# More staging slots, fewer and halved masks ahead, and another order of mixes, queries and block matmuls

## The diff under test

- The space of the four XR2 residual buffers serves as two more staging slots through unit 3. The first four residual loads wait for six mixes instead of four, and each of the next five for a mix of its own.
- Eight masks instead of ten go out in the front, behind tiles 9 to 14 instead of 5 to 14; all eight are halved twice on GpSimd (three before), so that VectorE sums a quarter of each.
- Later masks go out 6 for each 5 units up to a lead of 16 units, instead of 2 for each unit up to a lead of 12.
- The block matmul of the first group stands inside tile 14 of `gen`; those of groups 2, 3, 4, 5 and 6 stand behind output tiles 5, 10, 17, 23 and 31, where they stood behind 6, 12, 20, 28 and 36.
- ScalarE takes all queries before the h of groups 2 and 3. VectorE has units 1, 2 and 3 between the scores and unit 4 ahead of the softmax's sum.

```diff
--- before.py
+++ after.py
@@ -24,20 +24,20 @@
 NOUT = 4 * NS
 NHALF = NU // 8
 NSTG = 6
+NXS = 2
 NLENT = 16
 NXR2 = 4
 NXR = 9
 RING = 20
 EPS = 1e-5
 ISQ32 = float(1.0 / np.sqrt(32.0))
-FIRST_MASKS = 10
-MASK_LEAD = 12
-
-
-MASKS_BEHIND = [0, 0, 0, 0, 0, 1, 1, 1, 1, 1, 1, 1, 1, 1, 1, 0]
+FIRST_MASKS = 8
+MASK_LEAD = 16
+
+
+MASKS_BEHIND = [0, 0, 0, 0, 0, 0, 0, 0, 0, 1, 1, 2, 2, 1, 1, 0]
 HELD_BACK = {10: 3, 12: 5, 22: 6}
-HALVED = 3
-SUMS_IN = [0, 0, 0, 0, 0, 0, 1, 1, 1, 1, 1, 1, 1, 1, 1, 1]
+SUMS_IN = [0, 0, 0, 0, 0, 0, 0, 0, 0, 0, 1, 1, 2, 2, 1, 1]
 ...
@@ -84,12 +84,16 @@
 
 def lent_tile(slot):
 
-    return NT - 1 - (slot - NSTG) // 2
+    return NT - 1 - (slot - NSTG - NXS) // 2
 
 
 def masks_by(u):
 
-    return min(FIRST_MASKS + 2 * max(u - 3, 0), u + MASK_LEAD, NU) if u >= 0 else FIRST_MASKS
+    if u < 2:
+        return FIRST_MASKS
+    if u <= 6:
+        return FIRST_MASKS + (8 * (u - 1) + 2) // 5
+    return min(16 + (6 * (u - 6) + 4) // 5, u + MASK_LEAD, NU)
 
 
 def masks_at(u):
@@ -101,15 +105,17 @@
 
 
     slot_of, use_of, wait_for = {}, {}, {}
-    last = [(-1 - i, None) for i in range(NSTG + NLENT)][::-1]
-    uses = [0] * (NSTG + NLENT)
+    slots = NSTG + NXS + NLENT
+    last = [(-1 - i, None) for i in range(slots)][::-1]
+    uses = [0] * slots
     count = 0
 
-    def put(piece, sem, value, tile=NT):
+    def put(piece, sem, value, tile):
 
         nonlocal count
-        open_to = [b for b in range(NSTG + NLENT) if b < NSTG or tile < lent_tile(b)
-                   or (piece[0] == "x" and tile == lent_tile(b))]
+        open_to = [b for b in range(slots) if b < NSTG or (b < NSTG + NXS and tile <= NT)
+                   or b >= NSTG + NXS and (tile < lent_tile(b)
+                                           or piece[0] == "x" and tile == lent_tile(b))]
         b = min(open_to, key=lambda i: last[i][0])
         uses[b] += 1
         slot_of[piece], use_of[piece], wait_for[piece] = b, uses[b], last[b][1]
@@ -124,10 +130,11 @@
             put(("m", m), "v_mask", m + 1, ti)
             m += 1
     for u in range(NU):
+        tile = NT if u < 4 else NT + 1
         for m in masks_at(u):
-            put(("m", m), "v_mask", m + 1)
-        put(("w", u), "v_mix", u + 1)
-        put(("W", u), "v_mix", u + 1)
+            put(("m", m), "v_mask", m + 1, tile)
+        put(("w", u), "v_mix", u + 1, tile)
+        put(("W", u), "v_mix", u + 1, tile)
     return slot_of, use_of, wait_for
 
 
@@ -136,20 +143,23 @@
 ...
+def mixed_by(step):
+
+    return min(step + 9 + min(step // 2, 3), NU)
 
 
 def blocks_behind(j):
 
-    if j == 6:
-        return 2
-    h, rest = divmod(j + 12, 8)
-    return h if rest == 0 and 3 <= h < NHALF else None
-
-
-def mixed_by(step):
-
-    return min(step + 9 + min(step // 2, 3), NU)
+    for h in range(2, NHALF):
+        summed = next(u for u in range(NU) if masks_by(u) >= 8 * h + 8)
+        at = next(step for step in range(NU) if mixed_by(step) > summed) + 2
+        assert at <= next(step for step in range(NU) if mixed_by(step) > 8 * h)
+        if at == j:
+            return h
+    return None
 
 
 def build_nc():
@@ -196,7 +206,9 @@
         b = SLOT[piece]
         if b < NSTG:
             return STG.ap()[:, b * 1024:(b + 1) * 1024]
-        at = lent_tile(b) * 2048 + (b - NSTG) % 2 * 1024
+        if b < NSTG + NXS:
+            return XR2.ap()[:, (b - NSTG) * 1024:(b - NSTG + 1) * 1024]
+        at = lent_tile(b) * 2048 + (b - NSTG - NXS) % 2 * 1024
         return XN.ap()[:, at:at + 1024]
 
     def xb_words(half):
...
@@ -380,24 +392,16 @@
             normalise(0)
             for i in range(5, 8):
                 qk_load(i)
-            for r in range(1, 4):
+            m = 0
+            for r in range(1, NT):
                 squares(r)
+                for _ in range(SUMS_IN[r]):
+                    halve_mask(m)
+                    m += 1
                 normalise(r)
-            for i in range(0, 2):
-                wh_load(i)
-            for r in range(4, 6):
-                squares(r)
-                normalise(r)
-            halve_mask(0)
-            squares(6)
-            normalise(6)
-            halve_mask(1)
-            squares(7)
-            normalise(7)
-            halve_mask(2)
-            for r in range(8, 16):
-                squares(r)
-                normalise(r)
+                if r == 3:
+                    for i in range(0, 2):
+                        wh_load(i)
             g.wait_ge(S["c_ld"], 48)
             g.tensor_tensor(BIAS.ap()[:, 0:NS], BIAS.ap()[:, 0:NS],
                             BIAS.ap()[:, NS:2 * NS], op=ALU.add).then_inc(S["g_bias"], 1)
@@ -481,20 +485,18 @@
             def res_load(j):
                 a.dma_start(xres(j), xr_d[j]).then_inc(S["xr%d" % (j % NXR)], 16)
 
-            scores_q(11)
-            scores_q(12)
-            scores_q(13)
-            h_out(2)
-            scores_q(14)
-            scores_q(15)
-            h_out(3)
+            for ti in range(11, NT):
+                scores_q(ti)
             a.wait_ge(S["v_sub"], 1)
             a.activation(ex, sc, AF.Exp, bias=0.0, scale=1.0).then_inc(S["a_exp"], 1)
-            a.wait_ge(S["v_mix"], 4)
+            h_out(2)
+            h_out(3)
+            a.wait_ge(S["v_mix"], 6)
             for j in range(NXR2):
                 res_load(j)
             a.wait_ge(S["p_tr"], 2)
             for j in range(NXR2, NXR):
+                a.wait_ge(S["v_mix"], j + 4)
                 res_load(j)
             for j in range(NOUT):
                 a.wait_ge(S["v_ev"], j + 1)
@@ -560,7 +562,7 @@
 
             def mask_sum(m):
                 x = stage(("m", m)).bitcast(I32).rearrange("p (b r) -> p b r", r=32)
-                if m < HALVED:
+                if m < FIRST_MASKS:
                     v.wait_ge(S["g_half"], 2 * m + 2)
                     x = x[:, :, 0:8]
                 else:
@@ -643,17 +645,17 @@
                     m += 1
                 factors(r)
             scores(10)
+            blocks_on(0)
+            mask_w(0)
             turn(NT - 1)
-            blocks_on(0)
             scores(11)
             scores(12)
+            add_w(0)
+            mix(1)
             scores(13)
-            mask_w(0)
-            add_w(0)
-            mask_w(1)
-            add_w(1)
+            mix(2)
             scores(14)
-            mask_w(2)
+            mix(3)
             scores(15)
             sc3 = sc.rearrange("p (t e) -> p t e", e=8)
             ex3 = ex.rearrange("p (t e) -> p t e", e=8)
@@ -662,6 +664,7 @@
             v.wait_ge(S["v_sm"], 1)
             v.tensor_tensor(sc3, sc3, mx_t.broadcast_to((128, 16, 8)), op=ALU.subtract)\
                 .then_inc(S["v_sub"], 1)
+            mix(4)
             v.wait_ge(S["a_exp"], 1)
             v.tensor_reduce(z_t, ex3, axis=AX.X, op=ALU.add).then_inc(S["v_sm"], 1)
             v.wait_ge(S["v_sm"], 2)
@@ -672,14 +675,10 @@
                            [list(zr_t.ap[0]), [1, 16], [0, 8], [0, 16]])
             v.tensor_tensor(wexp.rearrange("p (t e r) -> p t e r", t=16, e=8), ex_b, zr_b,
                             op=ALU.mult).then_inc(S["v_wx"], 1)
-            add_w(2)
-            mask_w(3)
-            add_w(3)
-            mix(4)
+            mix(5)
             gate_h(0)
-            mix(5)
+            mix(6)
             gate_h(1)
-            mix(6)
             mix(7)
             u = 8
             for j in range(NOUT):
@@ -787,10 +786,10 @@
                     for r in JOINED_BEFORE.get((ti, piece), ()):
                         join_stats(r)
                     gen(ti, piece)
-                if ti == 14:
-                    t.wait_ge(S["c_ld"], 48)
-                    t.wait_ge(S["v_rs"], NT)
-                    blocks(0)
+                    if (ti, piece) == (14, 3):
+                        t.wait_ge(S["c_ld"], 48)
+                        t.wait_ge(S["v_rs"], NT)
+                        blocks(0)
                 if end == 8:
                     for _ in range(H_PARTS_BEHIND[ti]):
                         gen_h(n_h // 4, n_h % 4)
```

More of the change, by code:

```diff
@@ L138, in in_own_tile, with blocks_behind @@
     return [s for s in range(4 * r, 4 * r + 4)
-            if SLOT["x", s] >= NSTG and lent_tile(SLOT["x", s]) == r]
-def blocks_behind(j):
-    if j == 6:
-        return 2
-    h, rest = divmod(j + 12, 8)
-    return h if rest == 0 and 3 <= h < NHALF else None
+            if SLOT["x", s] >= NSTG + NXS and lent_tile(SLOT["x", s]) == r]
 def mixed_by(step):
     return min(step + 9 + min(step // 2, 3), NU)
+def blocks_behind(j):
+    for h in range(2, NHALF):
[5 more added lines that the diff above has]
+    return None
 def build_nc():
@@ L282, in build_nc @@
     for name in (
-        ["c_qm", "c_ld"] + ["st%d" % i for i in range(NSTG + NLENT)]
+        ["c_qm", "c_ld"] + ["st%d" % i for i in range(NSTG + NXS + NLENT)]
         + ["qw%d" % i for i in range(8)] + ["hw%d" % i for i in range(2)]
```

## The program it belongs to

```python
xn = layernorm(x)                                   # no scale, no shift
bm = mask.reshape(128, 32, 128, 32).sum(axis=(1, 3)) > 0   # block has any one in it
w  = weight * bm (broadcast over 32 x 32 blocks)
attn = einsum('sk,nk->sn', xn, w) + bias
q, k = xn @ Wq.T, xn @ Wk.T                         # 8 experts x 32
gate = softmax((q * k).sum(32) / sqrt(32))          # over the 8 experts
h    = xn @ A.T                                     # 8 experts x 16
ffn  = xn @ W.T + b + combine(gate, h, Bm)          # combine has rank 128
out  = x + attn + ffn
```

## Where the time went without the edit

| | us |
|---|---|
| median of 3 runs | 1153.6 |
| profiled execution: time | 1154.06 |
| profiled execution: span of its slowest core | 1152.5 |
| spans of the 8 cores | 1143.4 to 1152.5 |
| PE busy | 1075.5 |
| DVE busy | 662.2 |
| ACT busy | 111.2 |
| POOL busy | 85.8 |

### Its profile

How to read it: one execution, slowest core, us unless ns; L and a number is a source line. 1 busy time by engine, 2 the same in 40 slices (tenths; PEclk the granted TensorE clock), 3 DMA queues, 4 the chain that set the end, 5 groups by cost and what they waited for, 6 DMA issues and landing times.

```text
span 1152.5 us, 14591 instructions; the slowest of 8 cores (1143.4 to 1152.5 us)
## 1 busy us (share of the span) xinstructions
PE 1075.5 (93%) x4928; PEld 485.7 (42%) x4928; DVE 662.2 (57%) x781; ACT 111.2 (10%) x196; POOL 85.8 (7%) x105
## 2 busy tenths in 40 slices
PE   0579999976989999999999999999999999999998
PEld 0234444432434444444444444444444444444443
DVE  2466876666766666666656565656565656544211
ACT  3466672100000000000000000000000000000000
POOL 2246542000000000000000000000000000000000
PEclk9879999988999999999999999999999999999999
DMA  8999765599999999999999989899999999965210
GB/s 234 236 297 323 236 205 187 153 337 316 316 320 312 324 320 317 322 317 316 318 315 312 298 294 299 293 292 292 302 291 295 292 302 297 291 225 185 75 43 37
DMA packets 104618, 309.43 MB, mean 268 GB/s; under 512 B 12000, under 2 KB 13152, under 8 KB 104544
## 3 DMA queue, kind: packets, MB, share of 16 engines
q1 hardware_dynamic: 64944, 235.01, 64.1%
q10 hardware_dynamic: 37008, 67.19, 17.9%
q0 software_dynamic: 2592, 6.29, 3.4%
HBM read 281.18 MB, written 33.55 MB: 273 GB/s over the span
## 4 chain that ended last, share of the span: by engine, by line
PE 77%; DMA 12%; DVE 4%; issue 3%; ACT 2%; POOL 1%; SPq 0%; DVEq 0%; ACTq 0%; POOLq 0%
PE PS L765 69%; DMA STG<-mask 6%; PE PS L713 4%; PE PS L779 2%; DMA XN<-xs 2%; PE PS L731 2%; DMA STG<-wf 1%; DMA STG<-xs 1%; DMA WR<-wqk 1%; DVE MS L572 1%; POOL R L354 1%; DVE XN L547 1%; DMA STG<-wa 1%; ACT WH L426 1%; ACT R L440 1%
## 5 line engine op out<-in xcount | busy, mean ns | idle before, releaser
L765 PE MATMUL PS<-XN,WR 128*128 128x512 bf16 x4096 | 911.2, 381 | 5.8 <-DVE WR L604 5.8
L765 PEld LDWEIGHTS PS<-XN,WR 128*128 128x128 bf16 x4096 | 401.9, 98 | 491.9 <-issue 14.9
L604 DVE TENSOR_TENSOR WR<-STG 128x1024 bf16<-128x1024 f32 x128 | 156.9, 1225 | 59.0 <-DMA STG<-wf 48.7
L588 DVE TENSOR_TENSOR STG<-STG,BME 128x1024 f32<-128x1024 f32 x128 | 156.2, 1220 | 43.2 <-DMA STG<-wa 41.8
L572 DVE TENSOR_REDUCE MS<-STG 128x32 bf16<-128x1024 int32 (+1 forms) x122 | 147.1, 1206 | 22.9 <-DMA STG<-mask 22.3
L713 PE MATMUL PS<-WR,XN 128*128 128x512 bf16 x512 | 124.5, 402 | 15.0 <-DVE XN L547 12.9
L621 DVE SCALAR_TENSOR_TENSOR R<-PS,BIAS,R 128x512 f32<-128x512 f32 x70 | 52.4, 749 | 148.5 <-PE PS L779 148.4
L621 DVE SCALAR_TENSOR_TENSOR XR<-PS,BIAS,XR 128x512 f32<-128x512 f32 x58 | 43.4, 749 | 126.1 <-PE PS L779 126.1
L713 PEld LDWEIGHTS PS<-WR,XN 128*128 128x128 bf16 x512 | 52.5, 105 | 80.1 <-issue 29.6
L369 POOL DMA_DIRECT2D R<-BmT x8 | 4.3, 537 | 732.2 <-PE PS L779 703.7
L547 DVE STREAM_TRANSPOSE XN<-R 128x512 f32<-128x512 f32 x64 | 40.6, 684 | 17.9 <-POOL R L354 10.3
(11 more groups left out here) (50 smaller groups left out, 209.6 us busy)
## 6 DMA issues: line engine op xcount, KB each, us to landing
STG<-wa SPq DMA_DIRECT2D x128, 512.0 KB, 6.4
STG<-wf SPq DMA_DIRECT2D x128, 512.0 KB, 7.3
STG<-mask SPq DMA_DIRECT2D x122, 512.0 KB, 8.8
XN<-xs SPq DMA_DIRECT2D x38, 512.0 KB, 15.4
R<-xr ACTq DMA_DIRECT2D x70, 256.0 KB, 7.2
out<-R ACTq DMA_DIRECT2D x70, 256.0 KB, 5.0
XR<-xr ACTq DMA_DIRECT2D x58, 256.0 KB, 6.5
out<-XR ACTq DMA_DIRECT2D x58, 256.0 KB, 4.6
```

The costliest lines, as they stand in the source:

```text
L588: v.tensor_tensor(w4, w4, bass.AP(blk_on.tensor, blk_on.offset, [list(blk_on.ap[0]), [1, 32], [0, 32]]), op=ALU.mult).then_inc(S["v_mul"], 1)
L604: v.tensor_tensor(WR.ap()[:, (u % RING) * 1024:(u % RING + 1) * 1024], stage(("w", u)), stage(("W", u)), op=ALU.add)\
L765: mm = t.matmul(out_bank(j).rearrange("p (t k) -> p t k", t=4), WR.ap()[:, at:at + 128], xn[:, 4 * g:4 * g + 4, 8 * v + b, :], start=(v == ...
```

## A guess before measuring

Transfers were taken to bound the kernel from 215 us, through block matmuls waiting for mask sums. Mask 32 near 303 us plus 14.2 against 326.4 gave about 9 us, less 1 to 2: 1146 us, range 1140 to 1153.

## On the chip

About level: a run takes 0.31% less time than it did.

The changed kernel takes 1150.2 us (median of 11 runs, 1149.13 to 1151.64) against 1153.6 us (11 runs, 1152.51 to 1155.95): ratio 0.9969, 95% interval 0.9961 to 0.9977, 3.4 us or 0.3% faster. The forecast was 7.6 us. The profiled execution took 1151.64 us, with spans of 1139.3 to 1150.1 us.

What follows compares the result with a forecast made beforehand.

Steps and rivals of the forecast that it cites:

- The bound and the hole: Transfers bind from 215 us; block matmuls wait for mask sums, 9.24 and 3.00 us; ahead, ScalarE waits 12.09 us for h.
- the bound stretch: From 215 us on, DMA engines are 95 to 101% busy while TensorE runs dry.
- The 24th mask sum at 259 us: At the block matmul after 24 masks: mask 24 is summed near 259 us instead of 278.
- the 20 us given for five mixes: After the ninth mix, behind the first eviction near 237 us, five mixes with sums and evictions take about 20 us.
- The transfers to be regained: In 190 to 215 us, queues moved about 2.3 MB; at 346 GB/s over 8 MB, 15 us more, not all counting.
- What closes the hole: Before 215 us: queries no longer wait for h, mixes 1 to 3 stand between scores, nine residual loads start later.
- Mask 32 comes 22 staged pieces after mask 24, 44 us instead of 48: Between the two sums: 22 staged pieces instead of 24, so mask 32 is summed near 303 us.
- nine residual loads start later: Residual loads put off, counted among the changes that close the hole before 215 us; no size of their own.
- 14.2 us for two more tiles: Block matmuls moved from behind 6 and 12 to 5 and 10 leave TensorE one and two more, about 7.1 us each.
- the 1 to 2 us that the prediction set aside: Possible loss from halved masks on GpSimd and a second drop of the granted clock: 1 to 2 us of the gain.
- The sum: Mask 32 near 303 us plus 14.2 us for TensorE's added work, against 326.4: about 9 us sooner.
- The forecast on the other side: Contention takes the saved transfers: mask 24 at 272 us, mask 32 near 316, time about 1157 us; chance of slower 0.11.

## Review

### Why the prediction was wrong

**The main cause of the measured outcome.** The changed kernel has summed the 32nd mask 17.3 us sooner (309.10 us for 326.43), mostly because the new orders, ScalarE's queries ahead of h and VectorE's mixes between the scores, close a hole in the weight transfers. Put alone into the kernel before, these orders are worth 12 us by the instant of that sum (314.60 us) and about 15 us by the ratio (0.9871). But the change also puts the small block matmuls, which wait for mask sums, one and two output tiles sooner into TensorE's program. TensorE thus has 117 tiles left at the 32nd sum instead of 115, and from there to the end it takes 841.0 us for 826.1, 14.9 us more. What is left is 2.4 us of span (1152.5 and 1150.1) and 3.4 us of time. With nothing but the block matmuls put back behind tiles 6, 12, 20, ... the changed kernel has the ratio 0.9826 for 0.9970; 1.44% of 1155 us is 16.6 us. Moving them one tile sooner in the kernel before, which changes nothing else, makes it slower by 0.63%. The forecast had both sides of this; it was too high because it had the 32nd sum 6.1 us too early, above all because the put-off residual loads, and the outputs held behind them, lengthened the stretch between the 24th and the 32nd sum, which took 48.4 us and not 44.

**The bound and the hole: right.** The prediction said that block matmuls waiting for mask sums, and not weights, set the end, and that ahead of them the queues stood idle because the softmax and the mixes waited for h. In the changed kernel the DMA share from 200 to 215 us is 0.99 for 0.21, and both remaining waits are at the block matmul. Only the start of the bound stretch was read too early: from 215 to 230 us TensorE was still busy throughout, and it ran dry from 230 us on (13.51 us busy of 20). In the Trainium skill, "Perfetto Trace Analysis", section "Optimization Strategy", the advice is to find the gaps of the bounding engine and then the instruction that will update the semaphore it waits for; the trace agrees that this names the sum of the mask (9.77 and 9.97 us). The runs add that one can also move the instruction that waits, as it stood in front of work that needed none of it: ratio 0.9826 for 0.9970.

**The 24th mask sum at 259 us: right within 2 us.** The block matmul that waits for it starts at 260.70 us. The first eviction, at 236.4 us, held the ninth unit back as said. Part of the agreement is luck: 237 us and the 20 us given for five mixes make 257 and not 259, and the stretch took 24 us, in which the queues ran dry at first (0.79 from 230 to 250 us). The transfers to be regained were also added up low: 8.65 MB less 2.26 MB at 346 GB/s is 18 us and not 15, but nothing further was worked out from that.

**What closes the hole: half right.** The prediction said that the queries no longer wait for h, that mixes stand between the scores, and that residual loads start later. The two orders together do close it: alone in the kernel before they raise the share from 200 to 215 us from 0.21 to 0.95. But with h of groups 2 and 3 in front of the last queries again, as before, the changed kernel keeps its ratio (0.9966). The transfers then run dry only in part between 200 and 215 us (share 0.77), and the wait for the first eviction, which comes in either case, absorbs the difference.

**"Mask 32 comes 22 staged pieces after mask 24, 44 us instead of 48": wrong, and this is the step that failed.** It took 48.4 us (260.70 to 309.10). The stretch before took 48.1 us with 24 pieces (278.30 to 326.43); the count of 22 was right. The estimate scaled the time by the staged pieces, 48 x 22/24, and left out what shares the same engines with them. These are the queues' loads in the changed kernel in that stretch (queue, packets, MB, share of the time; q1 carries the staging, q10 residuals and outputs):

```profile
DMA packets 5405, 15.71 MB, mean 325 GB/s; under 512 B 597, under 2 KB 597, under 8 KB 5401
...
q1 hardware_dynamic: 3197, 11.63, 75.5%
q10 hardware_dynamic: 2204, 4.02, 23.6%
```

And in the kernel before, from 278.3 to 326.4 us:

```profile
DMA packets 4986, 15.21 MB, mean 316 GB/s; under 512 B 548, under 2 KB 548, under 8 KB 4984
...
q1 hardware_dynamic: 3351, 12.20, 79.3%
q10 hardware_dynamic: 1633, 2.98, 18.9%
```

The staging fell by 0.57 MB, but residuals and outputs rose by 1.04 MB, which is 3.2 us at 325 GB/s. Not only the residual loads were put off. ScalarE issues the outputs too, in its program behind those loads, and so their waits hold the outputs back. The first tile is evicted at 236.40 us, and its output goes out at 256.68 us, behind the last of five loads that wait for mixes (ScalarE's queue on the slowest core of the changed kernel; the first time is that of the first of the group):

```profile
231.22 25.37 ACTq L486 DMA_DIRECT2D R<-xr  x5
256.68 1.18 ACTq L503 DMA_DIRECT2D out<-XR  x2
```

With the waits of these loads as they were before the change, the first output goes out as soon as its tile is evicted, from 234.84 us on:

```profile
235.67 5.15 ACTq L502 DMA_DIRECT2D out<-XR  x2
```

The Trainium skill says in "DMA: Bandwidth & Descriptors", section "Issuing engines are not separate DMA queues", that transfers issued by different engines run on the same 16 DMA engines and interleave; the share here agrees, as the two queues add up to 99.1% of the time. The prediction counted "nine residual loads start later" as help. They start later out of a stretch where the queues run dry (share 0.79 from 230 to 250 us; VectorE waits 5.26 us for the first eviction, and no staging load goes out from 231.64 to 238.37 us) into one where the queues are full. With the residual loads alone made early again, the share is 1.00 there, residuals and outputs are 2.36 MB instead of 4.02 between the two sums with the staging at 11.55 MB, the stretch takes 44.4 us on the slowest core, just what had been forecast, and the ratio is 0.9927. How much of this is the loads and how much the outputs held behind them was not run apart.

**14.2 us for two more tiles: right.** What the prediction calls groups 5, 6, 10 and 12 are output tiles. A tile takes 7.12 us, so two cost 14.2 us, and from the 32nd sum to the end the changed kernel takes 14.9 us more. The rest is the granted clock, which fell behind each long wait: in the five microseconds after the two waits of the changed kernel it is 0.51 and 0.53, which is the level of 1.2 GHz for 2.4. These are the two stretches:

```profile
261.00:266.00 5.00, 5.00 (x14) 1.75 (x13) 2.90 (x4) 0.00 (x0) 0.00 (x0) 0.51 1.01 357
309.00:314.00 5.00, 4.90 (x13) 1.93 (x14) 3.11 (x3) 0.00 (x0) 0.00 (x0) 0.53 0.98 321
```

The seven tiles behind the second wait (309.10 to 361.30 us, to the next block matmul) took 52.2 us where seven at 7.12 are 49.8: 2.4 us lost. Before, with 3.00 us of wait there, eight tiles (326.43 to 385.22 us) took 58.8 for 57.0 us: 1.8 us lost. So the second drop costs 0.6 us more, less than the 1 to 2 us that the prediction set aside for it and for the halving on GpSimd.

**The sum.** Forecast: 303 + 14.2 = 317.2 against 326.4, 9.2 us sooner, less 1 to 2. Measured: 309.1 + 14.2 + 0.6 = 323.9 against 326.4, 2.5 us sooner, and the spans differ by 2.4 us (1152.5 and 1150.1). Of the 6.7 us between the two sums, 6.1 us stand in the instant of the 32nd mask: 1.7 us from the 24th, and 4.4 us from the stretch behind it, which took 48.4 us for 44. The forecast on the other side, contention that puts the 24th mask at 272 us, did not occur.

**What stays open.** With late block matmuls the changed kernel has 0.9826 and the kernel before with the two orders alone 0.9871. Two slots, the mask plan, the halving and the put-off residuals are thus together worth about 0.45%, but the intervals (0.9806 to 0.9847 and 0.9844 to 0.9897) just overlap, and the parts were not run apart. Nor was VectorE's order alone. The kernel with late block matmuls and early residuals was not run either. And the ratios come from more than one chip: that of the early block matmuls against the late ones also stands on one chip (1154.2 us with early block matmuls and h in front of the last queries, 1138.3 us with late block matmuls), but no pair there differs in the block matmuls alone.

### What to carry to other kernels

An instruction that waits in the program of the bounding engine holds back all that stands behind it, whether that needs it or not. Its place is worth the time of the work that could have gone in front of it, so put it as late as its user allows while its input is scarce. When the input of a stretch is bound by transfers, add up all queues' bytes of the stretch, and before a load is put off, see whether it leaves a stretch where the queues are idle, and what else its engine has to issue behind it.

### What the runs showed of the hardware

Here, closing a hole of transfers paid only up to the next instant at which the slots' user waits for something else. With h in front of the last queries again, the share from 200 to 215 us was 0.77 for 0.99, and the ratio was 0.9966 for 0.9970, as most of the lost bytes were moved from 230 to 250 us, at 0.96 for 0.79. And halving eight masks on GpSimd in place of three (POOL busy 95.6 us for 85.8) came with a start of the output tiles at 207.24 us, 0.95 us sooner than before: no harm to the front is to be seen, though the halving was not run by itself.
